# Attention with two of eight pairs of row groups folded by ScalarE in every half

## The edit

In every half two of the eight pairs (numbers 3 and 7) are folded as in the first half, and in the second half pairs 0 to 3 as well, which run ahead of the first step. A folded pair takes part in a step of its own: two steps of a half make a pair. The units are spread over a half's steps as 4, 5, 3, 2, 3, 5, 3, 3. The two groups of value products of a step follow one another. The banks of scores are handed out in the order in which keys and pairs need them. GpSimd makes the negated keys of the later groups. The last tiles of the output projection are placed in other steps and split. In the projection ahead, the second half of the tokens makes its keys first, and their stores go out first. In the recurrence GpSimd weighs the second gates after layer 1's part and not before it, and the roots come in another order.

```diff
-STEP_UNITS = UNITS // TB
-STEP_ORDER = (("keys", 0), "tile", ("keys", 1), ("values", 0), "tile", "tile", ("values", 1), "tile")
+STEP_ORDER = (("keys", 0), "tile", ("keys", 1), "tile", ("values", 0), ("values", 1), "pair", "tile", "tile")
...
+ROW_PAIRS = FIRST_UNITS // 2
+AHEAD_PAIRS = 4
+EARLY_PAIRS = ROW_PAIRS + AHEAD_PAIRS
+FOLDED = (3, 7)
+PAIR_STEPS = {1: (1, 7), 5: (2, 3)}
+STEP_UNITS = (4, 5, 3, 2, 3, 5, 3, 3)
...
-WARM_ROWS, WARM_FIRST, WARM_UNIT, WARM_TURN, WARM_END = 16, 12, 1, 3, 5
-AHEAD_UNITS = 14
-TURN_BEHIND = 4
-
-FIRST_FILLS = ("pair",) * 2 + ("unit",) + ("unit", "unit", "pair") * (FIRST_PAIRS - 2) + ("unit",) * 3
+WARM_ROWS, WARM_FIRST, WARM_PAIR, WARM_LAST, WARM_END = 12, 12, 1, 10, 5
+TURN_BEHIND = 3
+
+FIRST_FILLS = ("pair",) * 2 + ("tile",) + ("tile", "tile", "pair") * (EARLY_PAIRS - 2) + ("tile",) * 4
...
-LAST_TILES = (("flip", 0), 2), (("flip", 1), 2), (("prod", 0), 4), (("prod", 1), 5)
+LAST_TILES = {1: ((("flip", 0), 2), (("flip", 1), 2), (("prod", 0), 3), (("more", 0), 4), (("prod", 1), 5), (("more", 1), 6)),
+              2: ((("flip", 0), 4), (("flip", 1), 4), (("prod", 0), 6), (("more", 0), 6), (("prod", 1), 6), (("more", 1), 6))}
...
+            folded = h == 0 or pair in FOLDED or (h == 1 and pair < AHEAD_PAIRS)
...
+    def pair_in(step):
+
+        ahead, pair = PAIR_STEPS.get(step % TB, (NH, 0))
+        return pair_of.get((step // TB + ahead, pair))
...
+    def score_bank(x):
+        return (2 + 2 * (score_slot[x] % 2)) * BANK
...
+                    pool.wait_ge(*pair_mm.upto(pair_of[2 * i - 1, FOLDED[-1]] + 1))
+                    negative_keys(pool, i).then_inc(negated.sem, 1)
...
-                if step:
-                    pe.wait_ge(*exped.upto(2 * (step - 1) + r + 1))
+                x = ("keys", 2 * step + r)
+                wait_scores_read(x)
...
+                    elif what == "pair":
+                        if pair_in(step) is not None:
+                            spread(("pair", pair_in(step)))
...
             for step in range(steps):
                 exps(step)
+                if pair_in(step) is not None:
+                    relu(pair_in(step))
```

In the projection and in the recurrence:

```diff
-QK_ORDER = (0, 2, 1, 3)
+QK_ORDERS = (0, 2, 1, 3), (2, 0, 1, 3)
...
-            write_pair(1, 0)
+            for i in (2, 0):
+                for half, (src, done) in enumerate(zip(halves, (qk_high, qk_low))):
+                    sp.wait_ge(*done.upto(4 + (1 if i == 2 else 2)))
+                    out = sp.dma_start(io["qk"][half, i, :, CW:2 * CW], src[:, 1, i, :])
+                    out.then_inc((keys_out if i == 2 else queries_out).sem, 16)
             write_pair(1, 1)
-            sp.wait_ge(*qk_out[0].upto(64))
+            sp.wait_ge(*keys_out.upto(32))
             stacks.load_first_keys(sp, 1, range(4))
...
+            weigh_gates(0)
             later.layer_1(pool)
             root(0, 0)
+            weigh_gates(1)
+            root(0, 1)
             later.layer_3(pool)
-            root(0, 1)
```

More of the change, by code:

```diff
@@ L1316, in root, with weigh_gates @@
                 pool.tensor_tensor(rstd[:, i, c, :], ve[:, i, c, :], m.neghalf[:, 0:CT], ALU.pow).then_inc(rstd_ready.sem, 1)
-            for c in range(CH):
+            def weigh_gates(c):
                 gates = g.g[:, c * CT:(c + 1) * CT, :]
                 pool.tensor_tensor(gates, gates, over_tiles(gn), ALU.mult).then_inc(gate_ready.sem, 1)
+            weigh_gates(0)
             later.layer_1(pool)
             root(0, 0)
+            weigh_gates(1)
+            root(0, 1)
             later.layer_3(pool)
-            root(0, 1)
             root(1, 0)
@@ L2192, in attention_rows @@
     qk_out = S("qk_out0", "qk_out1")
+    keys_out, queries_out = S("keys_out", "queries_out")
     cols_in, = S("cols_in")
@@ L2288, in qk_outputs @@
             def qk_outputs(c):
-                for n, i in enumerate(QK_ORDER):
+                for n, i in enumerate(QK_ORDERS[c]):
                     if dense and n == 2 and c + 1 < CH:
@@ L2373, in _ @@
             act.wait_ge(*stacks.preset.upto(2))
-            act.wait_ge(*qk_out[0].upto(64))
+            act.wait_ge(*keys_out.upto(32))
             stacks.load_first_keys(act, 1, (4, 5))
@@ L2401, in qk_products @@
                 pe.wait_ge(*(low_ready if dense else high_ready).upto(2 * (c + 1)))
-                for n, i in enumerate(QK_ORDER):
+                for n, i in enumerate(QK_ORDERS[c]):
                     if c:
-                        pe.wait_ge(*(qk_low if dense else scaled).upto(4 * (c - 1) + n + 1))
+                        pe.wait_ge(*(qk_low if dense else scaled).upto(4 * (c - 1) + QK_ORDERS[c - 1].index(i) + 1))
                     cols = slice(i * P, (i + 1) * P)
@@ L2442, in attention_rows @@
             qk_high=4 * CH, qk_low=4 * CH, v_mm=2 * CH, v_ready=T, dq_mm=0 if dense else CH, dq_ready=0 if dense else CH,
-            scaled=0 if dense else 4 * CH, qk_out0=32 * CH, qk_out1=32 * CH, cols_in=16 if layer == 1 else 0,
+            scaled=0 if dense else 4 * CH, qk_out0=32, qk_out1=32 * CH, keys_out=32, queries_out=32, cols_in=16 if layer == 1 else 0,
             rows_in=ROW_LOADS, film_in=16 * B)
@@ L2563, in attention @@
     above_at = a.at
-    above = a.f32(FIRST_PAIRS, 2, HALF)
+    above = a.f32(ROW_PAIRS, 2, HALF)
     minus_k = a.bf16(HG // 2, HALF)
     assert a.at <= RAW_AT + WL["proj"][0]
-    flipped, low_ready, proj_mm, proj_read = S("flipped", "low_ready", "proj_mm", "proj_read")
+    flipped, low_ready, proj_mm, proj_read = S("turned", "low_ready", "out_mm", "out_ready")
     dense = layer == 1
@@ L2578, in attention @@
     steps = NH * TB
-    units = FIRST_UNITS + (NH - 1) * UNITS
     def first_col(pair, odd):
         return (2 * (pair // TQ) + odd) * TQ + pair % TQ
[L2585 to L2594, removed]
+    row_units, last_of, folded_pairs = [], [], []
+    for h in range(NH):
+        for pair in range(ROW_PAIRS):
+            folded = h == 0 or pair in FOLDED or (h == 1 and pair < AHEAD_PAIRS)
+            for half in (1,) if folded else (0, 1):
+                row_units += [(h, first_col(pair, odd), half, (len(folded_pairs), odd) if folded else None) for odd in range(2)]
+            if folded:
+                folded_pairs.append((h, pair, len(row_units)))
+        last_of.append(len(row_units))
+    units, n_pairs = len(row_units), len(folded_pairs)
+    pair_of = {(h, pair): n for n, (h, pair, _) in enumerate(folded_pairs)}
     fills = {step: [] for step in range(-1, steps)}
     done, last_turn = 0, steps
+    upto = 2 * EARLY_PAIRS
     for step in fills:
-        upto = min(FIRST_UNITS + STEP_UNITS * (step + 1) + AHEAD_UNITS, units)
+        if step >= 0:
+            upto = min(upto + STEP_UNITS[step % TB], units)
         if step == last_turn:
@@ L2605, in attention @@
             fills[step].append(("unit", u))
-            h, n = divmod(u - FIRST_UNITS, UNITS)
-            if u >= FIRST_UNITS and n + 1 == (TURN_BEHIND if h else 2):
-                fills[step].append(("turn", h))
+            h = row_units[u][0]
+            if h and u + 1 == last_of[h - 1] + (TURN_BEHIND if h > 1 else 2):
+                fills[step].append(("turn", h - 1))
             if u == units - 1:
@@ L2613, in attention @@
             fills[step].append(("out", step // TB - 1))
-        fills[step] += [x for x, after in LAST_TILES if step == LAST_HALF + after]
+        fills[step] += [x for x, after in LAST_TILES[layer] if step == LAST_HALF + after]
     assert done == units
@@ L2619, in fills_of @@
         return list(fills[step])
-    ring = [x for step in range(-1, steps) for x in fills_of(step)] + [("out", NH - 1)]
+    def pair_in(step):
+        ahead, pair = PAIR_STEPS.get(step % TB, (NH, 0))
+        return pair_of.get((step // TB + ahead, pair))
+    scores = [("pair", n) for n in range(EARLY_PAIRS)]
+    for step in range(steps):
+        scores += [("keys", 2 * step), ("keys", 2 * step + 1)]
+        if pair_in(step) is not None:
+            scores.append(("pair", pair_in(step)))
+    score_slot = {x: n for n, x in enumerate(scores)}
+    def score_bank(x):
+        return (2 + 2 * (score_slot[x] % 2)) * BANK
+    ring = [x for step in range(-1, steps) for x in fills_of(step) if x[0] != "more"] + [("out", NH - 1)]
     slot_of = {x: n for n, x in enumerate(ring)}
@@ L2641, in ring_bank, with negative_keys @@
         return RING[slot_of[x] % len(RING)] * BANK
+    def negative_keys(eng, i):
+        whole = HALF_ROWS + SHIFT
+        return eng.tensor_scalar(minus_k[0:whole, :, :], k_st[0:whole, i % STACKS, :, HALF:L], -1.0, None, ALU.mult)
     def first_shifts(eng, odd):
@@ L2658, in load_maxima @@
                                  max_t[j * TQ:(j + 1) * TQ, q, :]).then_inc(row_in[q].sem, 16)
+            sp.wait_ge(*queries_out.upto(0))
             stacks.load_first_queries(sp, 1)
@@ L2681, in _ @@
             for i in range(NG):
-                if i == 2:
-                    add_output_bias(pool, m, layer)
                 if i == 3:
@@ L2698, in _ @@
```

(107 more changed lines are left out.)

19 lines of the change are left out of this document (9 added, 10 removed).

## The program it belongs to

```
def attention(h, Wqkv, bqkv, Wproj, bproj):          # layer 1; layer 2 is alike
    qkv = (h @ Wqkv + bqkv).reshape(B, L, 3, H, HD)
    q, k, v = jnp.moveaxis(qkv, 2, 0)
    attn = jnp.einsum('blhd,bmhd->bhlm', q, k) * scale
    attn = jax.nn.softmax(attn, axis=-1)
    out = jnp.einsum('bhlm,bmhd->blhd', attn, v).reshape(B, L, D)
    return out @ Wproj + bproj

o = _hgrn_scan(i, f)                                 # layer 0
o = _rmsnorm(o, gn, 1e-05) * jax.nn.silu(g)
```

## Where the time went without the edit

| | before |
|---|---|
| time, median of 3 runs | 904.4 us (902.65 to 904.62) |
| time of the profiled execution | 902.72 us |
| its span, slowest core | 901.0 us |
| PE busy | 702.4 us (78%) |
| DVE busy | 651.5 us (72%) |
| ACT busy | 545.1 us (60%) |
| POOL busy | 257.7 us (29%) |
| first and last exponential of the two attentions | 302.9 and 766.2 us |

### Its profile

How to read it: one execution, slowest core, us unless ns; L and a number is a source line. 1 busy time by engine, 2 the same in 40 slices (tenths; PEclk the granted TensorE clock), 3 DMA queues, 4 the chain that set the end, 5 groups by cost and what they waited for, 6 DMA issues and landing times. The chain is left out here.

```text
span 901.0 us, 16690 instructions; the slowest of 8 cores (895.3 to 901.0 us)
## 1 busy us (share of the span) xinstructions
PE 702.4 (78%) x5176; PEld 326.6 (36%) x5190; DVE 651.5 (72%) x1337; ACT 545.1 (60%) x715; POOL 257.7 (29%) x241
## 2 busy tenths in 40 slices
PE   1224576655789999999986897999999997567887
PEld 0111333323544333333343383333333333345555
DVE  3567775877774999999555467689999983787633
ACT  4868766346744488777863533537777777355422
POOL 1121246546634005010002644400361000255343
PEclk9657688687999999999998799989999999969899
DMA  8995100040044101000004003410100000221000
GB/s 256 339 313 165 43 1 0 2 139 14 1 111 108 36 2 37 3 2 2 2 1 152 1 1 112 117 36 2 37 2 2 2 2 2 66 86 42 1 1 12
DMA packets 18468, 50.77 MB, mean 56 GB/s; under 512 B 3904, under 2 KB 10957, under 8 KB 15950
## 3 DMA queue, kind: packets, MB, share of 16 engines
q1 hardware_dynamic: 17608, 49.18, 17.8%
q10 hardware_dynamic: 776, 0.53, 0.2%
HBM read 45.16 MB, written 4.47 MB: 55 GB/s over the span
## 5 line engine op out<-in xcount | busy, mean ns | idle before, releaser
L2969 ACT ACTIVATE arena<-ps 128x1024 f32<-128x1024 f32 x256 | 247.7, 1022 | 85.3 <-PE ps L2769 84.9
L2881 DVE TENSOR_REDUCE arena<-ps 128x1 f32<-128x512 f32 x448 | 276.2, 682 | 12.4 <-PE ps L2739 10.7
L2785 PE MATMUL ps<-arena 128*32 128x256 f32 x2048 | 160.8, 394 | 3.0 <-issue 1.0
L2739 PE MATMUL ps<-arena 48*128 48x512 bf16 x480 | 152.0, 385 | 2.1 <-DVE arena L2881 0.9
L2769 PE MATMUL ps<-arena 49*128 49x512 bf16 x512 | 115.2, 385 | 4.7 <-ACT arena L2969 4.2
L2739 PEld LDWEIGHTS ps<-arena 48*128 48x128 bf16 x480 | 40.6, 93 | 126.6 <-issue 122.4
L159 PE MATMUL ps<-ones 128*128 128x512 bf16 x312 | 82.0, 403 | 0.6 <-PEq L2222 0.6
L2031 POOL TENSOR_TENSOR arena<-arena,neghalf 128x4 f32<-128x4 f32 (+1 forms) x12 | 16.9, 1408 | 216.4 <-DVE arena L1997 119.8
L2785 PEld LDWEIGHTS ps<-arena 128*32 128x32 f32 x2048 | 43.6, 108 | 71.9 <-issue 66.6
L2165 PE MATMUL ps<-arena,w 128*128 128x512 bf16 (+1 forms) x237 | 56.4, 396 | 15.8 <-DVE arena L2157 11.0
L2694 POOL TENSOR_TENSOR arena<-arena,srow 128x64 f32<-128x64 f32 x64 | 18.1, 323 | 164.9 <-PE ps L2785 164.4
(11 more groups left out here) (393 smaller groups left out, 1155.6 us busy)
## 6 DMA issues: line engine op xcount, KB each, us to landing
arena<-in_ada_w SPq DMA_DIRECT2D x6, 1536.0 KB, 20.9
arena<-in_w SPq DMA_DIRECT2D x7, 1024.0 KB, 11.6
arena<-qk SPq DMA_DIRECT2D x72, 64.0 KB, 2.2
qk<-arena SPq DMA_DIRECT2D x16, 256.0 KB, 2.6
arena<-in_cond_w SPq DMA_DIRECT2D x1, 3584.0 KB, 13.9
arena<-in_w SPq DMA_DIRECT2D x3, 768.0 KB, 8.4
arena<-in_w SPq DMA_DIRECT2D x1, 2048.0 KB, 24.5
arena<-in_ada_w SPq DMA_DIRECT2D x1, 1792.0 KB, 10.3
```

The source lines that it names most:

```text
L2739: return nc.tensor.matmul(m.ps[:, bank:bank + BANK], q_st[rows, s, j // 2, q * P:(q + 1) * P], k_st[rows, s, j // 2, half * BANK:(half + 1 ...
L2785: mm = nc.tensor.matmul(m.ps[32 * j:32 * j + 32, PV_BANK + cols.start:PV_BANK + cols.stop], v_st[:, h // 2 % 2, t, j, :], prob[:, step % S ...
L2881: nc.vector.tensor_reduce(maxes[:, h % 2, col, half:half + 1], m.ps[:, bank:bank + BANK], AX.X, ALU.max).then_inc(maxed.sem, 1)
L2969: nc.scalar.activation(prob[:, step % SLOTS, 2 * r:2 * r + 2, :].rearrange("p j n -> p (j n)"), m.ps[:, (2 + 2 * r) * BANK:(4 + 2 * r) * B ...
```

## Measured

The edit cost 0.6% of the run time.

The changed kernel took 909.69 us (median of 4 runs, 908.69 to 910.09) against 904.19 us (median of 4). The ratio is 1.006, with a 95% interval of 1.0044 to 1.0076: slower by 0.6%, where a gain of 12 us was forecast.

A forecast was written before the change was run, and what follows sets the result against it. The bound was to move from VectorE (20.4 us a half) to TensorE (19.8): 4 us a layer, plus 1 from value products and 1.5 from the opening, about 6 a layer, 12 in all; predicted 892 us, between 883 and 902.

The forecast's parts named there:

- That VectorE set the pace before, at 20.4 us a half: Both attention stages: VectorE sets the pace at 2.55 us a step, 20.4 us a half, TensorE and ScalarE close behind.
- That VectorE's work would fall to 18.6 us a half: Attention halves: 28 maxima instead of 32, 17.3 us, and with normalising, negating and accumulator reads 18.6 us on VectorE.
- That TensorE would need 19.8 us a half and the half would then take 19.8 us: Attention halves: TensorE's summed work is 19.8 us and becomes the bound, saving 4 us a layer from 20.4 us a half.
- That the value products together save time: Attention steps: putting the value products together may take another 1 us off.
- That the folding moves work off VectorE at a small price on TensorE: Attention halves: four fewer maxima for VectorE; TensorE gets eight products for four, 0.60 us a folded pair against 0.32 us.
- The way to the slower side: ScalarE's queue and banks: half of each 0.97 us Relu lengthens its step, coupling eats the gain, 917 us; slower had 0.09.
- The opening: Start of each attention: four more pairs, but no 14 plain maxima before the first step and keys first, about 1.5 us less.

## Review

### Why the prediction was wrong

The words first. A half is a quarter of an attention's heads for half of its queries, done in eight steps. A unit is TensorE's scores of 128 queries against 512 keys, of which VectorE takes the row maxima, 32 units a half. In a step TensorE also makes scores again for ScalarE's exponentials (the keys) and multiplies exponentials with the values (the value products). Folding a pair means that TensorE makes differences of scores in four products, ScalarE takes their Relu, and VectorE then needs 28 maxima a half and not 32. The figures of a half are those of the fifth half of the first of these two attentions, on one core.

**The main cause.** The changed kernel is slower because each of two of its parts stretches the attentions' steady halves of eight steps, 21.0 us before, to about 22 us: the value products in one block, and the folding. With both undone and all else of the change kept the kernel took 900.39 us against 909.69, and a half 21.3 us. The value block alone, without folding, cost 11.5 us (911.91 us), the folding alone, with the value products apart, 8.5 us (908.91 us), or 9.5 and 6.9 us by the ratios to before (1.0074, 1.0045 and 0.9969, times 904 us); with the block there, the folding on top changes nothing that can be measured (911.91 and 909.69, with ratios of 1.0074 and 1.006 whose intervals overlap). For the folding alone the runs leave open what makes its price: with the value products apart TensorE waited 1.0 us a half for Relus, besides running the pairs' products.

**That VectorE set the pace before, at 20.4 us a half: not shown, and the length too short.** A half took 21.0 us, with 20.3 us of busy VectorE. The 20.4 came from 47 exponentials counted in 60 us, but that count takes in those that the window's edges cut; 45 of them begin in it. In the fifth half of the kernel before it was VectorE that waited for TensorE's units, and no wait of TensorE for VectorE shows, with TensorE busy for 20.85 us by the profile (engine and line, who it waited for: total us, times, longest):

```profile
DVE arena L2881 <- PE ps L2739: 0.5, 2, 0.3
```

So neither engine had much room, and no run shows what fewer maxima alone would have given.

**That VectorE's work would fall to 18.6 us a half: right.** Its busy time fell from 20.30 to 18.37 us.

**That TensorE would need 19.8 us a half and the half would then take 19.8 us: the step that failed.** The sum itself was not too small. The profile has TensorE busy for 20.25 us, which counts each product's way through the pipeline (by that measure it was 20.85 us before); by starts, the block of values took 1.00 us where the sum has 1.14, and a folded pair 0.45 where it has 0.60 (a length, not the distance to the next start), which would bring the sum down by eight times 0.14 and twice 0.15 us to about 18.4 us, an estimate. But the half took 22.1 us. I took the largest of three engines' sums for the length of the half, as if each had work in store whenever it was free. It hasn't. Units go through a ring of three banks, so VectorE has at most three maxima in store, 1.8 us at 0.60 us each, and TensorE runs its program in one order, so a unit that waits for a ring bank holds up the keys, and with them the exponentials. The waits of that half after the change show the circle (engine and line, who it waited for: total us, times, longest; L2921 is the row maximum, L2781 the unit, L2820 the keys, L3020 the exponential, L3010 the Relu, L2805 the pair):

```profile
DVE arena L2921 <- PE ps L2781: 3.3, 7, 1.0
...
ACT arena L3020 <- PE ps L2820: 2.3, 2, 1.5
...
PE ps L2781 <- DVE arena L2921: 1.3, 3, 0.5
ACT arena L3010 <- PE ps L2805: 1.1, 2, 0.7
...
PE ps L2820 <- ACT arena L3020: 0.5, 2, 0.3
```

TensorE's 20.25 busy us and 1.8 us of waiting, 1.3 of them for VectorE and 0.5 for ScalarE, make up the 22.1 us. The Trainium skill, page "TensorE: Matmul & The Clock Gate", section "The mechanism", says that matmuls begin and end strictly in program order; the trace agrees: with the Relus taken out, keys whose bank no Relu held began only at 393.69 us, behind a unit that had waited 0.51 us for VectorE and began at 393.68.

**That the value products together save time: the wrong sign.** The block is shorter by itself, 1.00 us against twice 0.57. But in it no unit starts. With the folding taken out and the block kept, TensorE started a unit at 392.34 us and the next at 393.68, 1.34 us later; VectorE then idled 0.19 us, and TensorE had waited 0.25 us for VectorE just before. Without folding, the half went from 21.3 us with the value products apart to 22.1 us with them together, with the same 32 maxima. I had forecast 1 us a layer off; without folding the block put 11.5 us on, over both layers.

**That the folding moves work off VectorE at a small price on TensorE: the price was sized, its effect not.** Per half TensorE gets eight products for four, and with the value block in place its busy time stays at 20.3 us (20.27 without folding, 20.25 with). VectorE's falls by 2.3 us. The half follows TensorE's order and not VectorE's sum, and nothing is gained: 22.1 us both ways. With products and Relus of the pairs left out and VectorE's 28 maxima kept, the kernel took 899.58 us and the half 21.2 us.

**The way to the slower side: right in direction, wrong in its cause.** I put it at the Relu in ScalarE's queue and banks, with 917 us; 909.69 were measured. With the Relus left out and the products kept the kernel took 908.86 us, the half 22.1 us: the Relus cost nothing that can be measured in the changed kernel's order. The eight products do; with them out as well (and the negated keys that GpSimd makes for them) 9.3 us came back. The negated keys are not the cause: halves of the changed kernel in which GpSimd does nothing are as long, 22.1 us. ScalarE had room, 18.0 busy us of 22.1; TensorE's place for 0.45 us a pair did not come free.

**The opening: right on average.** I forecast 1.5 us less a layer; one core shows 23.0 to 22.2 us and 23.0 to 20.0 us, 1.9 us a layer. What the rest of the change gains is small: with folding and value block undone the kernel took 0.9969 of the time before.

### What to carry to other kernels

Where three engines feed each other through few banks, don't take the length of a step for the largest busy sum. Write down for each engine how much work it can have in store (here three units, 1.8 us) and compare it with the longest stretch in which its feeder, in program order, does something else (here 1.0 us of values, 0.45 us of a pair, and what waits in front and behind: 1.34 us between two units without folding, 1.79 us in a step with a pair). The store must outlast that stretch and the hand-over at both ends: VectorE ran dry at 1.34 us already. Joining work of one kind into a block saves that engine 0.14 us a step and can cost more to the engines that it feeds. Before moving work from one engine to another, ask what the feeder between them has to run for it: here the relief of 2.3 us a half on VectorE was paid with products on the engine whose order sets the pace.

### What the runs showed of the hardware

Two groups of eight fp32 value matmuls of 128 x 32 weights take 0.57 us each when other matmuls stand between them, and 1.00 us together, so a second block of its own costs 0.14 us. A plain maximum from PSUM (128 x 512) and the fused add-and-maximum with a second operand from SBUF took the same, 685 and 686 ns. The fused one is followed by an accumulator read of 0.08 us, and the next maximum starts together with that read, so that back to back the fused ones follow each other by 0.61 us and the plain ones by 0.60 us (the changed kernel, core 1).
